# Attention maxima handed over in two halves, and expert rows loaded two tiles ahead of the weights

**Profile.** One profiled execution on the slowest core, in us unless ns is written; L12 is line 12 of the kernel. 1 busy time (PEld: TensorE's weight loads), 2 busy tenths in 40 slices (PEclk: granted clock), 3 DMA queues, 4 the chain that ended last, 5 costly groups with the idle time before them and its releaser, 6 DMA issues.

```text
span 690.8 us, 9862 instructions
## 1 busy us (share of the span) xinstructions
PE 484.0 (70%) x2378; PEld 286.4 (41%) x2378; DVE 311.2 (45%) x896; ACT 168.6 (24%) x380; POOL 334.6 (48%) x513
## 2 busy tenths in 40 slices
PE   1316848778776488784988888888878777778640
PEld 1202334435343234332465555555555445555420
DVE  2826645776667466634522333333333333333224
ACT  0100523343324234242121212222212212121110
POOL 5420405584848386687770000003175858838554
PEclk9999955765667566555998999999999999999985
DMA  6344987753443412112064888888998999989872
GB/s 210 60 86 80 183 307 236 248 125 112 96 124 93 119 57 105 70 62 99 23 214 124 244 256 261 255 249 269 290 273 264 295 274 272 282 262 281 276 227 76
DMA packets 74537, 128.47 MB, mean 186 GB/s; under 512 B 10568, under 2 KB 43848, under 8 KB 73232
## 3 DMA queue, kind: packets, MB, share of 16 engines
q1 hardware_dynamic: 62272, 92.84, 48.2%
q0 software_dynamic: 11184, 34.88, 14.4%
q10 hardware_dynamic: 1056, 0.46, 0.2%
HBM read 86.49 MB, written 41.45 MB: 185 GB/s over the span
## 4 chain that ended last, share of the span: by engine, by line
DMA 37%; SPq 18%; PE 14%; POOL 14%; issue 10%; DVE 5%; ACT 1%; ACTq 0%; POOLq 0%; DVEq 0%
DMA XR<-tok_rows 17%; DMA tok_rows<-zeros 6%; DMA YG<-mrows_d 5%; POOL tok_rows L439 5%; PE pt L1146 4%; SPq L319 4%; SPq L318 4%; DMA parts_d<-parts 3%; SPq L331 3%; SPq L326 2%; SPq L338 2%; PE pav L1001 2%; PE pj L1124 2%; PE pt L987 2%; DMA tok_rows<-h,idx 2%
## 5 line engine op out<-in xcount | busy, mean ns | idle before, releaser
L1131 PE MATMUL ps<-W,XT 128*128 128x352 f32 x356 | 123.1, 469 | 0.3 <-ACT XT L595 0.3
L724 DVE TENSOR_REDUCE mx<-ps 128x2 f32<-128x512 f32 x128 | 84.9, 686 | 51.5 <-PE ps L966 48.9
L561 ACT ACTIVATE PT<-pt 128x512 f32<-128x512 f32 x128 | 74.3, 596 | 103.9 <-PE pt L987 103.3
L966 PE MATMUL ps<-YG 76*128 76x256 bf16 x256 | 69.7, 376 | 40.2 <-DVE mx L724 23.8
L1146 PE MATMUL pt<-W,INTT 88*128 88x256 f32 x352 | 93.0, 387 | 0.0
L906 DVE COPY YR<-pt 128x256 f32<-128x256 f32 x88 | 37.3, 424 | 118.5 <-PE pt L1146 118.5
L507 POOL TENSOR_TENSOR poolpad<-powc 128x1 f32<-128x1 f32 x32 | 5.9, 198 | 163.0 <-DMA tok_rows<-YR 162.9
L987 PE MATMUL pt<-YG 79*128 79x256 bf16 x256 | 68.7, 373 | 21.8 <-DMA YG<-mt 12.3
L1124 PE MATMUL pj<-cs,XR 128*128 128x128 f32 x180 | 39.3, 301 | 59.5 <-DMA XR<-tok_rows 59.0
L439 POOL DMA_INDIRECT tok_rows<-h,idx x64 | 64.2, 1002 | 18.6 <-issue 16.1
L896 DVE TENSOR_TENSOR INT<-SIL,ps 128x176 f32<-128x176 f32 x89 | 30.0, 337 | 95.3 <-ACT SIL L600 95.3
(11 more groups left out here) (171 smaller groups left out, 564.3 us busy)
## 6 DMA issues: line engine op xcount, KB each, us to landing
W<-wexp_dram SPq DMA_DIRECT2D x92, 352.0 KB, 3.4
W<-wdown_dram SPq DMA_DIRECT2D x92, 192.0 KB, 3.9
tok_rows<-zeros POOLq DMA_DIRECT2D x33, 512.0 KB, 9.0
XR<-tok_rows SPq DMA_DIRECT2D x92, 128.0 KB, 3.6
tok_rows<-YR SPq DMA_DIRECT2D x88, 128.0 KB, 3.4
YG<-parts_d SPq DMA_DIRECT2D x72, 64.0 KB
YG<-parts_d SPq DMA_DIRECT2D x24, 192.0 KB
parts_d<-parts SPq DMA_DIRECT2D x8, 384.0 KB, 2.7
```

The lines of the kernel that those rows point to most:

```text
L561: nc.scalar.activation(PT[:, hp % QUAD, s, :, :], pt[:, n % 2, :].rearrange("p (h t) -> p h t", h=2), ACT.Exp).then_inc(S["probs_ready"], 1)
L724: v.tensor_reduce(mx[:, tt, 2 * u:2 * u + 2], ps[:, n % 2, :].rearrange("p (h s) -> p h s", h=2), AX.X, ALU.max).then_inc(S["s_used"], 1)
L966: last = mm(ps[:, n % 2, a * T:(a + 1) * T], Qst[0:ROWS, b % AHEAD, 2 * u + a, tt * P:(tt + 1) * P], Kst[0:ROWS, b % AHEAD, 2 * u + a, :], ...
L1131: last = mm(ps[:, n % 2, 0:2 * I], XT[:, n % 2, k, :], W[:, n % NBUF, k * 2 * I:(k + 1) * 2 * I], start=(k == 0), stop=(k == KF - 1))
```

**Starting point.**

| what | before |
|---|---|
| median of 3 runs | 691.0 us (686.01 to 696.41) |
| profiled execution | 693.1 us, its span 690.8 us |
| mean granted TensorE clock | 0.833 |
| busy: PE, DVE, ACT, POOL | 484.0 (70%), 311.2 (45%), 168.6 (24%), 334.6 (48%) us |
| chain that ended last: DMA, SPq, PE, POOL, issue, DVE | 37%, 18%, 14%, 14%, 10%, 5% |
| largest piece of that chain | DMA XR<-tok_rows, 17% |
| moved by DMA | 128.47 MB, mean 186 GB/s |

**Task.**

```
x = x + tanh(g_xattn) * xattn(layernorm(x), ctx, mask, mask)
x = x + tanh(g_ffn)   * moe(layernorm(x))

xattn: 1x1 projections q, k, v over 128 channels; 16 heads of 8 channels; 256 targets, 256 sources
       dot  = mask * (q.k / sqrt(8)) - (1 - mask) * 1e6
       amap = softmax(dot, sources) * mask ;  out = amap v
moe:   64 experts in 8 groups, inner width 176; sigmoid scores + bias
       4 groups by the sum of their two best, then the best 8 experts of a token
       out = sum over 8 of 2.5 * w_k * down_k( silu(gate_k h) * up_k h ) + shared experts (width 352)
```

**Patch.** In the attention, the heads' maxima are handled in two halves of eight heads. The order of the 16 score units changes so that both token tiles of heads 0 to 7 come first; the first half is split by VectorE after unit 7, transposed by TensorE after unit 9 of the period, and copied and stored by ScalarE after its exponential 11. The second half goes where all of it went before, at the period's end. `scores_t` waits for the first half ahead of unit 0 and for the second ahead of unit 8. Some pieces are also reordered: ScalarE's `second_part` comes right after `first_part`, VectorE's `first_rest` comes earlier, and on GpSimd `last_part` moves between the scatters and the zero fills move ahead of `weights`.

In the tile loop, the rows of tile i+2 are loaded in turn i, as soon as the row transposes of tile i-2 have freed the buffer, and ahead of the weights of tile i. Before, the rows of tile i were loaded right behind its weights. `tok_rows` and its zero filling grow by four tiles, since rows are now read further ahead.

```diff
+NPAD = 2 * NBUF
-FILL_FIRST = 16 * ((E + NBUF + FILL_ROWS) // NBUF)
+FILL_FIRST = 16 * ((E + NPAD + FILL_ROWS) // NBUF)
...
@@ sync: load_tiles
+                    sp.wait_ge(S["xt_ready"], (r - 1) * NBUF + n + 3)
+                    sp.nop(nofuse=True)
+                    load_rows(i + 2, (n + 2) % NBUF)
                     sp.wait_ge(S["y_ready"], (r - 1) * NBUF + n + 1)
                     sp.nop(nofuse=True)
                     load_expert(e, n)
-                    load_rows(i, n)
...
             for n in range(NBUF):
                 load_rows(n, n)
+            for n in range(2):
+                sp.wait_ge(S["xt_ready"], n + 1)
+                sp.nop(nofuse=True)
+                load_rows(NBUF + n, n)
@@ gpsimd: period
                     scatter(b - 2, 0, 3)
+                if b + AHEAD - 1 < B:
+                    last_part(b + AHEAD - 1)
+                if b >= 2:
+                    scatter(b - 2, 3, 5)
                 if b:
                     row_scale(b - 1)
                 if b >= 2:
-                    scatter(b - 2, 3, TOP)
+                    scatter(b - 2, 5, TOP)
                     keep_tiles(b - 2)
-                if b + AHEAD - 1 < B:
-                    last_part(b + AHEAD - 1)
                 if b + AHEAD < B:
                     inputs(b + AHEAD)
-                if b >= 2:
-                    weights(b - 2)
                 if b == 0:
                     fill_rows(0, FILL_HALF)
                 elif b == 1:
-                    fill_rows(FILL_HALF, E + NBUF + 2 * FILL_ROWS - FILL_HALF)
+                    fill_rows(FILL_HALF, E + NPAD + 2 * FILL_ROWS - FILL_HALF)
                 else:
-                    fill_rows(b * FILL_ROWS + E + NBUF, FILL_ROWS)
+                    fill_rows(b * FILL_ROWS + E + NPAD, FILL_ROWS)
+                if b >= 2:
+                    weights(b - 2)
@@ scalar
-            def max_rows(b):
-                act.wait_ge(S["mtp_ready"], b + 1)
-                if b:
-                    act.wait_ge(S["max_stacked"], 16 * PARTS * b)
-                nc.scalar.activation(mt[:, :], mtp, ACT.Copy).then_inc(S["mt_ready"], 1)
-                act.wait_ge(S["mt_ready"], b + 1)
+            def max_rows(b, half):
+                turn = 2 * b + half
+                act.wait_ge(S["mtp_ready"], turn + 1)
+                if b:
+                    act.wait_ge(max_in[half], 16 * PARTS * b)
+                nc.scalar.activation(mt[:, half, :], mtp, ACT.Copy).then_inc(S["mt_ready"], 1)
+                act.wait_ge(S["mt_ready"], turn + 1)
                 for i in range(PARTS):
-                    row = Qst[ROWS + i:ROWS + i + 1, b % AHEAD, :, :]
-                    act.dma_start(row, mt[i * HEADS:(i + 1) * HEADS, :]).then_inc(S["max_stacked"], 16)
+                    row = Qst[ROWS + i:ROWS + i + 1, b % AHEAD, half * HH:(half + 1) * HH, :]
+                    act.dma_start(row, mt[i * HH:(i + 1) * HH, half, :]).then_inc(max_in[half], 16)
...
                 if b + AHEAD - 1 < B:
                     first_part(b + AHEAD - 1)
+                    second_part(b + AHEAD - 1)
                 for n in range(UNITS_S):
                     probs(b, n)
...
-                    if n == 6 and b + AHEAD - 1 < B:
-                        second_part(b + AHEAD - 1)
...
+                    if n == 11 and b + 1 < B:
+                        max_rows(b + 1, 0)
                 if b + 1 < B:
-                    max_rows(b + 1)
+                    max_rows(b + 1, 1)
@@ vector
-                    tt, u = n // HH, n % HH
+                    tt, u = n % 2, n // 2
...
+            def split_max(b, half):
...
                 if nxt:
-                    maxima(b + 1, 2, 4)
+                    maxima(b + 1, 2, 3)
+                if new:
+                    first_rest(b + AHEAD - 1)
+                if nxt:
+                    maxima(b + 1, 3, 4)
                 if prev:
                     residual(b - 1)
                 if nxt:
-                    maxima(b + 1, 4, 6)
-                if new:
-                    first_rest(b + AHEAD - 1)
-                if nxt:
-                    maxima(b + 1, 6, 10)
+                    maxima(b + 1, 4, 8)
+                    split_max(b + 1, 0)
+                    maxima(b + 1, 8, 10)
@@ tensor
-                if n == 0:
-                    pe.wait_ge(S["max_stacked"], 16 * PARTS * (b + 1))
+                if n % HH == 0:
+                    pe.wait_ge(max_in[n // HH], 16 * PARTS * (b + 1))
...
+                    if n == 9 and nxt:
+                        transpose_max(b + 1, 0)
                     if n == 15 and prev:
                         ranks(b - 1)
                 if nxt:
-                    transpose_max(b + 1)
+                    transpose_max(b + 1, 1)
                 attend(b, QUADS - 1)
```

More of the change, by code:

```diff
@@ L78, in build @@
     ALU, ACT, AX = mybir.AluOpType, mybir.ActivationFunctionType, mybir.AxisListType
-    tok_rows = nc.dram_tensor("tok_rows", [(TILES + NBUF) * P, T], f32).ap()
+    tok_rows = nc.dram_tensor("tok_rows", [(TILES + NPAD) * P, T], f32).ap()
     ctx = ExitStack()
@@ L136, in build @@
         mres = sb("mres", [P, 2, HEADS])
-        mparts = sb("mparts", [P, 2, PARTS, HEADS], bf16)
-        mt = sb("mt", [PARTS * HEADS, T], bf16)
+        mparts = sb("mparts", [P, 2, 2, PARTS, HH], bf16)
+        mt = sb("mt", [PARTS * HH, 2, T], bf16)
         PT = sb("PT", [P, QUAD, 2, 2, T])
@@ L219, in build @@
         vps = pj[:, 1, 0:2 * C].rearrange("p (s o) -> p s o", s=2)
-        mtp = pj[0:PARTS * HEADS, 1, 2 * C:2 * C + T]
+        mtp = pj[0:PARTS * HH, 1, 2 * C:2 * C + T]
         lgp = pmi[:, 0:E]
@@ L239, in build @@
             mrows_ready mrows_out qk_proj v_proj split_ready parts_out stacked v_ready s_ready s_used mparts_ready ones_ready
-            mtp_ready mt_ready max_stacked st_ready probs_ready av_quad av_copied avt_ready o_ready ot_ready
+            mtp_ready mt_ready st_ready probs_ready av_quad av_copied avt_ready o_ready ot_ready
             mv2_ready rs2_ready h_ready ht_ready ht_copied lg_ready lg_exp mb_ready rank_ready counted slot_sums slot_ready idx_ready match_ready weights_ready tables_kept pool_order idx_copied
@@ L250, in build @@
         yg_in = [sem(f"yg_in{n}") for n in range(B)]
+        max_in = [sem(f"max_in{n}") for n in range(2)]
         yg_last = [sem(f"yg_last{k}") for k in range(TOP)]
@@ L585, in _ @@
                 second_part(b)
-            max_rows(0)
+            max_rows(0, 0)
+            max_rows(0, 1)
             for b in range(B):
@@ L722, in maxima @@
                     dve.wait_ge(S["s_ready"], UNITS_S * b + n + 1)
-                    tt, u = n // HH, n % HH
+                    tt, u = n % 2, n // 2
                     v.tensor_reduce(mx[:, tt, 2 * u:2 * u + 2], ps[:, n % 2, :].rearrange("p (h s) -> p h s", h=2),
                                     AX.X, ALU.max).then_inc(S["s_used"], 1)
-            def split_max(b):
-                dve.wait_ge(S["s_used"], UNITS_S * (b + 1))
+            def split_max(b, half):
+                turn = 2 * b + half
+                dve.wait_ge(S["s_used"], UNITS_S * b + HEADS // 2 * (half + 1))
                 if b:
[L731 to L735, removed]
+                    dve.wait_ge(S["mtp_ready"], turn - 1)
+                part = mx[:, :, half * HH:(half + 1) * HH]
+                step(v.tensor_copy(mparts[:, half, :, 0, :], part))
+                step(v.tensor_tensor(mres[:, :, 0:HH], part, mparts[:, half, :, 0, :], ALU.subtract))
+                step(v.tensor_copy(mparts[:, half, :, 1, :], mres[:, :, 0:HH]))
+                v.tensor_tensor(mparts[:, half, :, 2, :], mres[:, :, 0:HH], mparts[:, half, :, 1, :], ALU.subtract).then_inc(S["mparts_ready"], 1)
+                dve.wait_ge(S["mparts_ready"], turn + 1)
             def choose_scores(b):
@@ L847, in period @@
                     maxima(b + 1, 14, 16)
-                    split_max(b + 1)
+                    split_max(b + 1, 1)
                 if prev:
@@ L857, in _ @@
                     set_up()
-            maxima(0, 0, UNITS_S)
-            split_max(0)
+            for half in range(2):
+                maxima(0, half * HH, (half + 1) * HH)
+                split_max(0, half)
             for b in range(B):
@@ L952, in project @@
                 if b >= AHEAD - 1:
-                    pe.wait_ge(S["mt_ready"], b - AHEAD + 2)
+                    pe.wait_ge(S["mt_ready"], 2 * (b - AHEAD + 2))
                 for s in range(2):
@@ L968, in scores, with transpose_max @@
                 last.then_inc(S["s_ready"], 1)
-            def transpose_max(b):
-                pe.wait_ge(S["mparts_ready"], b + 1)
+            def transpose_max(b, half):
+                turn = 2 * b + half
+                pe.wait_ge(S["mparts_ready"], turn + 1)
                 pe.wait_ge(S["v_ready"], min(b + AHEAD - 1, B))
+                if turn:
+                    pe.wait_ge(S["mt_ready"], turn)
                 for tt in range(2):
```

(8 more changed lines are left out.)

**Forecast.** The prediction took DMA throughput to bound the tile loop after the change, at 290 to 295 GB/s and 3.08 us a tile. It summed 691 - 25 (loop) - 7 (attention) = 659 us, range 640 to 679.

**Outcome.** Change in run time: -2.7%.

The kernel after took 671.16 us (median of 4 runs, 670.77 to 675.29) against 690.49 us for the kernel before in the same session. The ratio is 0.9731, with a 95% interval of 0.9689 to 0.9772: faster by 2.7%. Some executions of a kernel run in a slower state, and ratios use the other ones alone, so a ratio need not be the quotient of two medians. The profiled run has a span of 668.9 us and a mean granted clock of 0.852.

What follows compares the result with a forecast made beforehand.

Steps and rivals of the forecast that it cites:

- 25 us in the loop: Tile loop: at 3.08 us a tile instead of 3.36 the loop takes 271 us, 25 us less.
- The row load as the pace setter of the loop: Tile loop: TensorE's row transposes wait 99.2 us for XR in 80 waits; rows asked for earlier remove that wait.
- What holds the loop next: Tile loop after the change: weights' round trip allows 2.9 us a tile, TensorE 2.7; DMA stops it first at 3.08.
- 1.0 us of issues inside a round trip: Tile loop, weights' trip: about 1.0 issue, 5 landing, 2.7 work, 8.7 us over three tiles, 2.9 us each.
- The DMA ceiling: Tile loop: DMA limits at 290 to 295 GB/s, 3.08 us a tile; 2.9 us would need 310 GB/s.
- The attention, 7 us: Attention periods: earlier zero fills and halved maxima gain 15 us, 8 are given back, 7 net.
- What is given back: Attention periods: ScalarE's three more small stores per period, 1.8 to 3.4 us, and VectorE's second split cost 8 us.
- The lost clock, the strongest way to a slower kernel: Denser tile loop loses TensorE's clock; half near 3.9 us a tile gives about 705 us; slower by over 2%: 0.04.

**Why the forecast held, and which of its steps did not.**

The main cause of the gain is that the tile loop no longer waits for its rows, as forecast: 13.5 of the 21.9 us between the two profiled spans. Loading rows two tiles ahead of the weights, as the only change, took the loop from 302.6 to 290.1 us and the kernel to 0.9898 of its time (0.9843 to 0.9953). The rest is the attention: that part alone gave 0.9886 (0.9839 to 0.9934). By whole times the two parts can't be told apart in size. Both together gave 671.16 us against 690.49.

The forecast was 659 us, with a range of 640 to 679, from 25 us in the loop and 7 in the attention. The time fell inside the range, but only because the range was wide: the loop, the larger term, gave about half of what was forecast. Point by point:

- **The row load as the pace setter of the loop: right.** TensorE's 99.2 us of waits for rows disappeared.
- **What holds the loop next: wrong.** The forecast said that DMA throughput would stop it at 3.08 us a tile, a gain of 25 us; it measured 3.29 and 13.5 us. The step that failed counted of the sync engine only 1.0 us of issues inside a round trip. Its whole turn is one chain: it reads the expert's number, works out addresses, issues four transfers and passes three waits, 3.00 us, or 3.17 us with the loop's own overhead shared by four turns. It waited 3.7 us in 268 us. Turns of the same length, 3.02 us, stood in the trace of the kernel before. With 34% fewer bytes a tile the loop got longer (307.1 us), as two issues had become longer; with the result's store issued by ScalarE, at equal bytes, it fell to 266.1 us and the kernel to 648.93 us. So the loop after the change is bound in the main by the sync engine's instructions. The weights' landing is still 18.4% of its chain, so DMA is close behind.
- **The DMA ceiling: it exists, but lies behind that.** With the store moved, DMA was at a share of 0.97 to 1.00 and 297 to 307 GB/s up to 600 us, 3.02 us a tile. The forecast had put the ceiling at 290 to 295 GB/s, for which no run gave a source. The kernel before moved 268 GB/s at a share of 0.88 and 275 at 0.89, which scales to 305 and 309 GB/s at a share of 1, and that is what was measured. Its mean rate of 270 GB/s said nothing of who held it down.
- **The attention, 7 us: the sum came out, by luck, as its terms were not measured.** The forecast gave 15 us to the earlier fills together with the halved maxima, and took 8 back. With the tile-loop part in place and of the attention only the fills moved ahead, nothing more was gained (ratio 0.9886 against 0.9898 with the tile-loop part alone). Three of GpSimd's four waits for zeros went. TensorE's wait of about 8 us at a period's head for the rows of the maxima stayed, and these rows became the largest piece of the chain. So GpSimd's path and the maxima's path were of nearly the same length. With the halves and the other reorderings but the fills put back behind, the ratio was 0.9801 (0.9727 to 0.9875), between the full change's 0.9731 and 0.9898, and its interval overlaps both. How much the halves bring without the fills stays open.
- **What is given back: seen only in part.** The forecast blamed ScalarE's extra stores and VectorE's second split. The trace shows another piece as well, the second part of the projections, moved ahead of the first exponential: TensorE waited 4.75, 3.75, 3.46 and 3.46 us for ScalarE at four heads of periods (the first was 8.47 us before), and in the third of them the moved part makes some 2.0 of the 3.46 us. One of the last periods, which has no projections, grew from 29.5 to 30.7 us. The stores and the split don't explain that: with both of them but the fills behind it took 28.8 us, and with neither of them but the fills ahead 30.7. No run isolates the price of the stores, of the split or of the moved second part.
- **The lost clock, the strongest way to a slower kernel: it did not come.** The granted clock stayed at 0.96 to 1.00 in the loop, and with the store moved it was 1.00 from 440 to 600 us even at 3.02 us a tile. The price of this rival was also off: half of 88 tiles at 3.9 instead of 3.08 us adds 36 us to 659, which is 695 and not 705.

**What to carry to other kernels.**

When a wait is taken out of a loop, add up the whole turn of the engine that issues its transfers, with address work, value loads and passed waits, and treat that sum as a limit like a busy engine: the busy columns don't count it, and what shows it are "issue" and SPq pieces in the chain and an issuer that hardly waits. Two issues of the same line with no wait between them give the length of a turn even before the change. A DMA share of 0.9 is no proof that DMA is the limit; ask whether its issuer ever waits. Where two chains are nearly as long as each other, as GpSimd's zero fills and the maxima's rows here, shortening one alone can show nothing, and that says nothing against shortening both.

**What the runs showed of the hardware.**

- A load of half the partitions was dearer to issue than the whole one: 0.51 against 0.33 us and 0.44 against 0.33 us on the sync engine, for 64 of 128 and 48 of 96 partitions. No run shows the reason; in both cases the source is one contiguous block of DRAM.
- Moving one 128 KB store a tile from the sync engine to ScalarE, at equal bytes, shortened the loop by 23.0 us in 88 tiles, 0.26 us each. The Trainium skill, "DMA: Bandwidth & Descriptors", section "Issuing engines are not separate DMA queues", says that starting transfers from several engines saves only the issuing sequencer's time, "which is usually small relative to the DMA itself". The trace agrees that this is what was saved: the weight loads landed no sooner after their issue (4.3 and 5.0 us in the median, 3.6 and 4.4 before the store was moved). One issue is small beside that, 0.33 to 0.36 us. But four issues and their surroundings at 3.17 us a tile outlasted what DMA needed for the tile's bytes, 3.02 us.
- The DMA engines moved 305 to 308 GB/s in the loop at a share of 1.00, with the store moved. From 440 to 600 us of the kernel with the moved store:

```profile
440.00:600.00 160.00, 137.34 (x620) 94.92 (x620) 57.51 (x155) 30.65 (x102) 104.32 (x111) 1.00 1.00 308
```
